# Window attention and dynamic convolution on one core: values computed per half of the output partitions and moved by ScalarE, with a new order in each slot

### Which function is being tuned?

```python
def _L0_conv_ref(x, qkv_w, qkv_b, proj_w, proj_b, rpb_table):   # 6 heads of 16, windows of 8x8, shift 4
    xs = jnp.roll(x, shift=(-SS, -SS), axis=(2, 3))
    ...
    xw = ...reshape(-1, N, DIM)                                 # N = 64 tokens of a window
    qkv = (xw @ qkv_w.T + qkv_b).reshape(-1, N, 3, HEADS, HD).transpose(2, 0, 3, 1, 4)
    q, k, v = (qkv[0], qkv[1], qkv[2])
    attn = jnp.einsum('bhqd,bhkd->bhqk', q * SCALE, k)
    attn = attn + bias[None]                                    # relative position, then the shift's mask
    ...
    attn = jax.nn.softmax(attn, axis=-1)
    out = jnp.einsum('bhqk,bhkd->bhqd', attn, v).transpose(0, 2, 1, 3).reshape(-1, N, DIM)
    out = out @ proj_w.T + proj_b
    ...
    return jnp.roll(out, shift=(SS, SS), axis=(2, 3))
...
x = x + _L0_conv_ref(_gn(x), ...)   # _gn: group norm of 32 groups
x = x + _L1_conv_ref(_gn(x), ...)   # depthwise 7x7, its taps computed from the pooled input
return x
```

### Which lines change?

The values are computed window by window: two matmuls per window, one with the weights of the even heads into partitions 0 to 63, one with those of the odd heads into 64 to 127, 48 columns each. The weights are loaded into that order by three transfers in place of one. ScalarE moves the result in two copies; VectorE's four copies go. In a slot, TensorE now does transposes, dense products, scores, values. ScalarE takes the exponential after the moving of the transposes, VectorE does its sum for slot n + 1 first and the bias and maximum for n + 3 last, and GpSimd subtracts for slot n + 2 and multiplies for n + 1 (before: n + 3 and n + 2).

```diff
 AHEAD = 3
+VH = PAIRS * HD
 K = 7
...
         rc = [sb(f"rc{i}", [P, GH]) for i in range(4)]
-        wqkv = sb("wqkv", [C, 2 * C + P])
+        wqkv = sb("wqkv", [C, 3 * C])
         wp = sb("wp", [C, C])
...
-        CONST_DMAS = 18
+        CONST_DMAS = 20
...
                     sp.wait_ge(s_cleared, 1)
-                    const(wqkv[:, 0:3 * C], qkv_wT)
+                    const(wqkv[:, 0:2 * C], qkv_wT[:, 0:2 * C])
+                    for a in range(2):
+                        wv = qkv_wT[:, 2 * C:].rearrange("c (j a d) -> c j a d", a=2, d=HD)[:, :, a, :]
+                        const(wqkv[:, 2 * C + VH * a:2 * C + VH * (a + 1)].rearrange("c (j d) -> c j d", d=HD), wv)
                     for a in range(3):
...
         def _(pool):
-            nc.gpsimd.memset(wqkv[:, 3 * C:], 0.0)
             nc.gpsimd.memset(ones[:], 1.0).then_inc(s_cleared, 1)
...
                         left = 2 * KU - 1 - i if last else AHEAD
-                        if left >= AHEAD:
-                            sub_max(i + AHEAD, n + AHEAD)
-                        if left >= AHEAD - 1:
-                            mult(i + AHEAD - 1, n + AHEAD - 1)
+                        if left >= 2:
+                            sub_max(i + 2, n + 2)
+                        if left >= 1:
+                            mult(i + 1, n + 1)
                         if h == 1 and not (first and k == 0):
...
                     pool.wait_ge(s_cleared, 3)
-                for i in range(AHEAD):
+                for i in range(2):
                     sub_max(i, WG * b + i)
-                for i in range(AHEAD - 1):
-                    mult(i, WG * b + i)
+                mult(0, WG * b)
                 row(b, 0, True, False)
...
+            def evac_v(ua, i):
...
+                act.wait_ge(s_vmm, ua + 1)
+                for a in range(2):
+                    src = ps_vy[N * a:N * (a + 1), 0:UW * VH].rearrange("k (w d) -> k w d", d=HD)
+                    dst = v[i][N * a:N * (a + 1), :, :].rearrange("k w (j a d) -> k (w j) a d", a=2, d=HD)
+                    last = nc.scalar.activation(dst[:, :, a, :], src, ACT.Copy)
+                last.then_inc(s_v, 1)
...
                             evac_ot(ua - 1, (k - 1) % 2)
-                        if not (last and i + AHEAD - 1 >= 2 * KU):
-                            exp(i + AHEAD - 1, n + AHEAD - 1)
                         evac_pt(n)
+                        more = not (last and i + 2 >= 2 * KU)
                         if h == 0:
...
                                 evac_k(ua + 2, k % 2)
+                            if more:
+                                exp(i + 2, n + 2)
                             if not (last and k >= 1):
...
                         else:
+                            if not (last and k == KU - 1):
+                                evac_v(ua + 1, (k + 1) % 2)
                             if not (first and k == 0):
...
                                     copy_rows(r - 1, q)
+                            if more:
+                                exp(i + 2, n + 2)
                             if not (last and k >= 1):
...
                             evac_q(UNITS * (b + 1) + i, i)
+                        if g == 11:
+                            evac_v(UNITS * (b + 1), 0)
                         if g in (13, 19):
...
             first_units(0)
+            act.wait_ge(s_cleared, 3)
             for i in range(2):
...
                 evac_k(i, i)
+                if i == 0:
+                    evac_v(0, 0)
             sample(0, False)
...
-            def evac_v(ua, i, w):
...
-                dve.wait_ge(s_vmm, ua + 1)
-                for par in range(2):
-                    src = ps_vy[N * w:N * (w + 1), :].rearrange("k (p j a d) -> k p j a d", p=UP, a=2, d=HD)
-                    dst = v[i][N * par:N * (par + 1), :, :].rearrange("k (p w) (j a d) -> k p w j a d", w=2, a=2, d=HD)
-                    last = nc.vector.tensor_copy(dst[:, :, w, :, par, :], src[:, :, 0:PAIRS, par, :])
-                last.then_inc(s_v, 1)
...
                         left = 2 * KU - 1 - i if last else AHEAD
-                        if left >= AHEAD:
-                            ahead = i + AHEAD
-                            edge = ahead % (2 * KU) == 2 * KU - 1
-                            bottom = isinstance(r, int) and r + ahead // (2 * KU) == ROWS - 1
-                            add_bias(ahead, n + AHEAD, edge, int(bottom))
-                            row_max(ahead, n + AHEAD)
-                        if h == 1 and not (last and k == KU - 1):
-                            evac_v(ua + 1, (k + 1) % 2, 0)
-                        if left >= AHEAD - 1:
-                            row_sum(i + AHEAD - 1, n + AHEAD - 1)
-                            invert(i + AHEAD - 1, n + AHEAD - 1)
-                        if h == 1 and not (last and k == KU - 1):
-                            evac_v(ua + 1, (k + 1) % 2, 1)
+                        if left >= 1:
+                            row_sum(i + 1, n + 1)
+                            invert(i + 1, n + 1)
                         if h == 0:
...
                                 evac_y(b, r if k > 0 else r - 1, (k - 1) % KU)
+                        if left >= AHEAD:
+                            ahead = i + AHEAD
+                            edge = ahead % (2 * KU) == 2 * KU - 1
+                            bottom = isinstance(r, int) and r + ahead // (2 * KU) == ROWS - 1
+                            add_bias(ahead, n + AHEAD, edge, int(bottom))
+                            row_max(ahead, n + AHEAD)
...
                     row_max(i, WG * b + i)
-                for i in range(AHEAD - 1):
-                    row_sum(i, WG * b + i)
-                    invert(i, WG * b + i)
+                row_sum(0, WG * b)
+                invert(0, WG * b)
                 row(b, 0, True, False, stats)
...
             dve.wait_ge(s_zero, 16)
-            for w in range(2):
-                evac_v(0, 0, w)
...
                             assert link.steps() == N_GN
-                        if g == 12:
-                            for w in range(2):
-                                evac_v(UNITS * (b + 1), 0, w)
                 dve.wait_ge(s_kcol, b + 1)
...
                 wait_past(pe, s_y, ua - 1)
-                for p in range(UP):
-                    last = mm(ps_vy[:, P * p:P * (p + 1)], xn[k][:, P * p:P * (p + 1)], wqkv[:, 2 * C:],
-                              start=True, stop=True)
+                for wi in range(UW):
+                    for a in range(2):
+                        last = mm(ps_vy[N * a:N * (a + 1), VH * wi:VH * (wi + 1)], xn[k][:, N * wi:N * (wi + 1)],
+                                  wqkv[:, 2 * C + VH * a:2 * C + VH * (a + 1)], start=True, stop=True)
                 last.then_inc(s_vmm, 1)
...
                 if h == 0:
-                    pe.wait_ge(s_v, 2 * (ua + 1))
+                    pe.wait_ge(s_v, ua + 1)
                     wait_past(pe, s_ot, ua)
...
-                pe.wait_ge(s_v, 2 * (ua + (1 if last_unit else 2)))
+                pe.wait_ge(s_v, ua + (1 if last_unit else 2))
                 for c in range(UP):
...
                         transpose(i, n, DENSE if first and k < 2 else 0)
-                        if not (last and i + AHEAD >= 2 * KU):
-                            pe.wait_ge(s_add, n + AHEAD)
-                            u = (h + AHEAD) // 2
-                            scores((h + AHEAD) % 2, n + AHEAD, ua + u, (k + u) % 2)
                         if h == 0:
...
                                 queries(ua + 3, (k + 1) % 2, (k + 3) % KU)
+                        if not (last and i + AHEAD >= 2 * KU):
+                            pe.wait_ge(s_add, n + AHEAD)
+                            u = (h + AHEAD) // 2
+                            scores((h + AHEAD) % 2, n + AHEAD, ua + u, (k + u) % 2)
                         attend(h, n, ua, k % 2)
```

### What did one profiled run look like?

How to read it: one execution, slowest core, us unless ns; L and a number is a source line. 1 busy time by engine, 2 the same in 40 slices (tenths; PEclk the granted TensorE clock), 3 DMA queues, 4 the chain that set the end, 5 groups by cost and what they waited for, 6 DMA issues and landing times.

```text
span 1737.6 us, 49278 instructions
## 1 busy us (share of the span) xinstructions
PE 1484.7 (85%) x19664; PEld 1057.8 (61%) x19664; DVE 1311.8 (75%) x2393; ACT 1075.8 (62%) x1734; POOL 1047.6 (60%) x850
## 2 busy tenths in 40 slices
PE   0099999994989999996798999999498999999776
PEld 0057776773566767775465777767356777777545
DVE  2369999994468999996456999998446888988634
ACT  0057788762457777784365777776145778777334
POOL 1038888882027888886004888888202789888600
PEclk9999999997999999998898999999699999999888
DMA  4312223322451322223543222322254121111165
GB/s 126 104 33 62 56 55 88 74 67 55 105 164 45 97 60 60 56 58 80 105 117 117 62 56 57 97 64 67 59 109 152 40 56 38 37 38 38 32 129 170
DMA packets 97341, 134.07 MB, mean 77 GB/s; under 512 B 18664, under 2 KB 68040, under 8 KB 97096
## 3 DMA queue, kind: packets, MB, share of 16 engines
q1 hardware_dynamic: 92104, 105.78, 23.4%
q10 hardware_dynamic: 5120, 26.74, 6.9%
HBM read 78.07 MB, written 27.70 MB: 61 GB/s over the span
## 4 chain that ended last, share of the span: by engine, by line
PE 50%; DVE 16%; POOL 11%; issue 10%; DMA 5%; SPq 3%; ACT 2%; POOLq 0%; DVEq 0%; ACTq 0%
PE ps_t L916 7%; PE ps_s L903 6%; PE ps_s L1008 5%; POOL area L355 5%; PE ps_o L929 5%; PE ps_qk L886 5%; DVE area L689 4%; PE ps_vy L938 4%; PE ps_vy L939 4%; PE ps_qk L882 3%; PE ps_vy L892 3%; DVE sm L698 3%; DMA chunk<-in_x 3%; PE ps_t L945 2%; POOL area L369 2%
## 5 line engine op out<-in xcount | busy, mean ns | idle before, releaser
L355 POOL TENSOR_TENSOR area<-area,mx 128x768 f32<-128x768 f32 x256 | 376.8, 1472 | 282.0 <-DVE mx L694 282.0
L360 POOL TENSOR_TENSOR area<-area,rc 128x768 f32<-128x768 f32 x256 | 376.5, 1471 | 52.9 <-DVE rc L702 52.8
L457 ACT ACTIVATE area<-area 128x768 f32<-128x768 f32 x256 | 215.8, 843 | 187.6 <-POOL area L355 186.8
L689 DVE TENSOR_TENSOR area<-ps_s,bias 128x768 f32<-128x768 f32 x256 | 244.9, 957 | 96.1 <-PE ps_s L903 90.1
L694 DVE TENSOR_REDUCE mx<-area 128x12 f32<-128x768 f32 x256 | 244.0, 953 | 8.9
L698 DVE TENSOR_REDUCE sm<-area 128x12 f32<-128x768 f32 x256 | 242.5, 947 | 3.8
L461 ACT ACTIVATE area<-ps_t 128x768 f32<-128x768 f32 x256 | 203.2, 794 | 43.1 <-PE ps_t L916 43.0
L916 PE MATMUL ps_t<-idn,area 128*128 128x128 f32 x1536 | 225.6, 284 | 0.8
L938 PEld LDWEIGHTS ps_vy<-wp,area 96*128 96x128 f32 x1024 | 163.0, 194 | 75.7 <-issue 60.9
L938 PE MATMUL ps_vy<-wp,area 96*128 96x96 f32 x1024 | 200.5, 278 | 8.2 <-DVE v L710 4.9
L929 PEld LDWEIGHTS ps_o<-area,v 128*32 128x32 f32 x6144 | 125.5, 110 | 134.2 <-ACT area L461 101.7
(11 more groups left out here) (131 smaller groups left out, 2098.6 us busy)
## 6 DMA issues: line engine op xcount, KB each, us to landing
x<-x ACTq DMA_DIRECT2D x64, 408.0 KB, 7.4
chunk<-in_x SPq DMA_DIRECT2D x128, 192.0 KB, 2.6
area<-toep SPq DMA_DIRECT2D x192, 128.0 KB, 3.3
out<-x SPq DMA_DIRECT2D x60, 384.0 KB, 4.9
slab<-in_x SPq DMA_DIRECT2D x32, 576.0 KB, 4.3
slab<-in_x SPq DMA_DIRECT2D x32, 192.0 KB, 4.7
kk<-in_w SPq DMA_DIRECT2D x4, 441.0 KB, 3.7
out<-area SPq DMA_DIRECT2D x4, 384.0 KB, 4.1
```

What stands on the lines that cost most here:

```text
L355: nc.gpsimd.tensor_tensor(s[i % 4], s[i % 4], mx[i % 4][:].unsqueeze(2).broadcast_to([P, GH, N]), ALU.subtract).then_inc(s_sub, 1)
L360: nc.gpsimd.tensor_tensor(s[i % 4], s[i % 4], rc[i % 4][:].unsqueeze(2).broadcast_to([P, GH, N]), ALU.mult).then_inc(s_p, 1)
L457: nc.scalar.activation(s[i % 4], s[i % 4], ACT.Exp).then_inc(s_exp, 1)
L689: tt(s[i % 4].rearrange("p (e j a) k -> p e j (a k)", e=2, a=2), ps_s[:, :, 0:2 * P].rearrange("p j (e n) -> p e j n", e=2), term, ALU.add ...
```

### How fast was the old version?

| | before |
|---|---|
| time, median of 3 runs | 1738.19 us (1733.88 to 1739.11) |
| time of the profiled execution | 1739.37 us, span 1737.6 us |
| TensorE matmul busy | 1484.7 us, 85% |
| VectorE busy | 1311.8 us, 75% |
| ScalarE busy | 1075.8 us, 62% |
| GpSimd busy | 1047.6 us, 60% |
| chain that ended last, by engine | TensorE 50%, VectorE 16%, GpSimd 11%, issue 10%, DMA 5% |

### Did it help?

The edit cost 4.5% of the run time.

| | before | after |
|---|---|---|
| time, median | 1738.65 us (1733.88 to 1741.21) | 1814.88 us (1810.57 to 1822.17) |
| ratio, 95% interval | | 1.0446 [1.0401, 1.0491] |
| TensorE matmul busy | 1484.7 us, 85% | 1500.5 us, 83% |
| VectorE busy | 1311.8 us, 75% | 1139.9 us, 63% |
| ScalarE busy | 1075.8 us, 62% | 1212.6 us, 67% |

A forecast was written before the change was run, and what follows sets the result against it. TensorE sets the attention stage's pace, busy 223.52 of 230 us. Per unit -0.54 - 0.05 - 0.1 + 0.3 = about -0.39 us, 128 times: -50 us, shaded to -45, giving 1693 us, range 1640 to 1755.

The forecast's parts named there:

- 0.3 us a unit for new waits: Attention unit: some 0.3 us that a fuller ScalarE gives back in new waits, set against the gains.
- credits of 0.69 us a unit: Attention unit: gains of 0.54 us from the transposes' wait, about 0.05 on TensorE's matmuls and 0.1 from the relieved VectorE.
- The credit for the late transposes: TensorE before the values product: moving transposes ahead of ScalarE's exponential should remove a 0.54 us wait per unit.
- The short matmuls: TensorE's values: 32 short matmuls instead of 8, at 27 to 41 ns each, 0.87 to 1.3 us against 1.16.
- The prediction's case for a slower time: Values matmuls: output halves not overlapping, 2.6 us, 1.46 us more a unit, time near 1830 us; chance of slower 0.22.
- ScalarE's copies: ScalarE, each unit: two 384-element copies, 0.45 us each, 0.9 us in all, fitting tightly into 1.97 us free.

### Why was the prediction wrong?

The prediction was 1693 us, faster, and the kernel took 1814.88 us.

**Main cause.** The new order of the slots made it slower. With the new values in the old order the kernel took 1730.78 us (ratio 0.9959 to the kernel before); with the new order and the old values it took 1814.73. Three places of the order account for it: scores with their bias and maximum at the end of a slot, GpSimd's sums of squares one pair of operations earlier, and ScalarE's exponential behind the move of the values. With the new values kept and all three put back, the time was 1735.57 us.

**How the three act together.** The first two each close a loop from transposes to transposes of two slots: through dense products, scores, bias, maximum, subtraction and multiply it took 9.14 us, and through values, squares, sums, subtraction and multiply 9.28 us. That is little more than the 9.07 us of a unit before; the unit after took 9.61 on average, since at the end of each row of four units the work that comes once a row falls into the loop as well (at one row's end three slots took 15.51 us, the next three 13.79). The difference of 0.55 us over 128 units is 70 us of the 76. As either loop alone suffices, undoing one gave nothing like the loss back: 1827.07 us with scores, bias and maximum put back, 1805.49 with the sums. Undoing both gave 1776.38 us, with a third loop of 9.14 us through the exponential, and putting that back as well gave the remaining 41. The exponential was moved only with the two loops already open, so what it costs by itself is not known.

**What the new values have to do with it.** The second and the third loop run through ScalarE's move of the values, which only the new values have. That the new order with the old values took the same time as the change is partly a coincidence: TensorE's granted clock was 0.95 to 0.97 in three of its four attention stages, and its time holds that too. In the fourth, at 1.00, the stage took 282.1 us in the kernel before, 291.8 with the new order alone and 302.1 with both (there at 0.99), so about half of the loss there came from the two together. That this half is the second and third loop is argued from the chains; no run has the old values with the scores put back.

**The step that failed.** The prediction summed the work of each engine and allowed 0.3 us a unit for new waits, from a fuller ScalarE, a figure that it worked out from no row. It never followed the chain from slot to slot in the new order: TensorE's 2.61 us of keys and projection had come between transposes and scores, GpSimd's sums had come ahead of one pair of its operations, and the exponential stood behind the values' matmuls. With credits of 0.69 us a unit and a measured loss of 0.55, the waits came to some 1.2 us by the prediction's sum instead of 0.3. Part of that is credit that was never there to gain; set against the new values in the old order, the new order cost 84 us, 0.66 us a unit.

**The credit for the late transposes was too large.** The prediction read 9.33 us for a unit and a wait of 0.54 us off one unit, and took the wait as a gain for all. In 230 us of attention before, some 25 units, that wait stands for 2.8 us in all, 0.11 us a unit (TensorE's product with the values, waiting for the transposes that ScalarE moves: total, times, longest):

```profile
PE ps_o L929 <- ACT area L461: 2.8, 6, 0.5
```

All of TensorE's idle time there was 6.48 us, about 0.26 us a unit. With the values alone it fell to 2.10 us, and the time by 0.4%: TensorE was close to its own limit, whatever the other engines give up. The wait did go away in the unit shown, as forecast, and one of 0.49 us came back before the transposes.

**The short matmuls were right.** The values of a unit as 32 short matmul records in two halves of the output were estimated at 0.87 to 1.3 us and took 1.14, 36 ns a record. The eight records before took 1.16 us, 145 ns for 128 columns; at that rate 48 columns would take 54 ns, an estimate. The Trainium skill, "TensorEngine Tiling (Array Packing)", section "Key Properties", says that different tiles of the array can load weights and multiply in parallel; 36 ns is in keeping with that, though no run keeps the halves from overlapping. The prediction's case for a slower time, that the two halves would not overlap, named about 1830 us; the time came near it by luck, from another cause.

**ScalarE's copies were right in size.** Moving the values with two ScalarE copies was estimated at 0.9 us a unit and took 0.98, and ScalarE was not the limit: 205.94 of 230 us busy in the kernel with the values alone, which is the fastest here. The Trainium skill, "Perfetto Trace Analysis", section "Optimizing Scalar/DVE Operations", says that with VectorE saturated it may make sense to give work to ScalarE; here VectorE fell from 217.26 to 182.99 us of 230 and the time by 0.4%, since TensorE set the pace.

### What carries over to other kernels?

When engines run in order and feed each other over several slots, follow one slot's result round until it comes back to the same engine, and divide by the slots it has: a loop of 9.1 us in two slots can't give a unit of less than 9.1 us, however the work is balanced. Work that comes rarer, here at the end of a row, counts too when it falls into the loop. Work that is needed by a later slot belongs ahead of work that waits for this one, on each engine. When undoing one suspect changes nothing, look at the chain again before dropping it: here two loops of nearly one length hid each other, and a third showed only when both were open. When two kernels take the same time, compare their clocks and stages before giving them the same cause.

### What did the runs show of the hardware?

Exchanging two lines of GpSimd's program, the multiply and the subtraction, made TensorE stand for 27.39 us of 230 in place of 17.26, and its granted clock in 150 to 380 us was 0.80 of full speed where the changed kernel without the exchange had 1.00. With the new order and the old values it stood for 25.96 us, and the clock was 0.96. The level is 2.4 GHz at full speed and 1.2 GHz below, so the engine ran at the lower one for part of that time. The ratio of 1.2543 with the lines exchanged holds the clock as well as the waits, and the runs do not separate them.
